# A graph network layer on one core: node stages spread over 4.5 group slots instead of 11, and a written-out order for the last two tiles

## The diff under test

Each engine's slot function gets another placement of the node stages: a tile's stages lie in 4.5 slots, some ahead of the edge matmuls of a slot and some behind. `node` now takes the number of tiles back directly. The order `Z, A, B` of the last three tiles is written out for each engine after the last slot; the empty slots are gone. The wait in `d_h2b` is now on `s2_ready`. The base of one bound in the test for ordered edges is changed along with it.

```diff
         def d_h2b(dve, m):
-            dve.wait_ge(e2_done, m.n + 1)
+            dve.wait_ge(s2_ready, m.n + 1)
...
-            slots((T - 2) * GROUPS, (T - 1) * GROUPS + LAST - EARLY + 1)
+            slots((T - 2) * GROUPS, T * GROUPS)
+            last_tiles()
-        def node(stage, eng, st, later, *more):
-            m = st.back(LAG + later)
+        def node(stage, eng, st, ago, *more):
+            m = st.back(ago)
             if m.live():
                 stage(eng, m, *more)
+        Z, A, B = (Step(0, T - n) for n in (3, 2, 1))
...
# ScalarE
+            def slot(t, g):
                 if g == 0:
+                    node(a_inv2, act, t, 2)
+                    node(a_topwT, act, t, 3)
+                    node(a_h2T, act, t, 3)
                 if g == 1:
+                    node(a_xn2T, act, t, 2)
+                    node(a_first, act, t, 2)
                 if g == 2:
+                    node(a_gex2, act, t, 2)
+                    node(a_a1, act, t, 1)
+                    node(a_s2, act, t, 2)
+                    node(a_h2, act, t, 2)
...
# TensorE
-            def slot(edge_st, edge_g):
-                st, g = before_group(edge_st, edge_g, -EARLY)
+            def slot(t, g):
                 if g == 0:
-                    wait(pe, y_ready, tiles(st.n - 6))
-                    wait(pe, x2_ready, tiles(st.n - 3))
-                    node(p_third, pe, st, 4)
-                    node(p_l2, pe, st, 1)
+                    wait(pe, y_ready, t.n - 3)
+                    node(p_l2, pe, t, 2)
                 if g == 1:
-                    wait(pe, h2T_ready, tiles(st.n - 5))
-                    node(p_xnT, pe, st, 0)
-                    node(p_first, pe, st, 2)
+                    wait(pe, a1_ready, t.n - 1)
+                    node(p_xn2T, pe, t, 2)
                 if g == 2:
-                    wait(pe, a1_ready, tiles(st.n - 2))
-                    wait(pe, xn2T_ready, tiles(st.n - 3))
-                    wait(pe, h_ready, tiles(st.n - 1))
-                    node(p_l1, pe, st, 0)
-                    node(p_xn2T, pe, st, 1)
-                    node(p_h2T, pe, st, 3)
-                edge(edge_aggregate, pe, edge_st, edge_g, 0)
+                    wait(pe, h2T_ready, t.n - 2)
+                    node(p_xnT, pe, t, 1)
+                edge(edge_aggregate, pe, t, g, 0)
+                if g == 0:
+                    node(p_topwT, pe, t, 3)
+                    wait(pe, h_ready, t.n - 1)
+                    node(p_h2T, pe, t, 3)
+                    wait(pe, x2_ready, t.n - 1)
+                    node(p_third, pe, t, 3)
                 if g == 1:
-                    node(p_topwT, pe, st, 3)
+                    node(p_first, pe, t, 2)
                 if g == 2:
-                    node(p_second, pe, st, 2)
+                    wait(pe, xn2T_ready, t.n - 1)
+                    node(p_l1, pe, t, 1)
+                    node(p_second, pe, t, 2)
+            def last_tiles():
# the stages in order, with the same waits: xnT(B), l2(A), l1(B), topwT(Z), h2T(Z), third(Z), xn2T(A), l2(B),
# first(A), xn2T(B), second(A), first(B), topwT(A), h2T(A), third(A), second(B), topwT(B), h2T(B), third(B)
...
# VectorE
+            def slot(t, g):
                 edge(edge_select, dve, t, g, -1)
                 edge(sources_ahead, dve, t, g, 0)
                 edge(edge_add, dve, t, g, 1)
                 if g == 0:
+                    node(d_x2, dve, t, 2)
+                    node(d_xn2, dve, t, 2)
+                    node(d_y, dve, t, 3)
                 if g == 1:
+                    node(d_gmax, dve, t, 2)
                 if g == 2:
+                    node(d_h, dve, t, 1, lambda eng: eng.wait_ge(added, adds))
+                    node(d_gsoft, dve, t, 2)
+                    node(d_xb, dve, t, 1)
+                    node(d_gtop, dve, t, 2)
+                    node(d_h2b, dve, t, 2)
+            def last_tiles():
# edge_add(last), h(B), x2(A), xb(B), xn2(A), y(Z), x2(B), xn2(B), gmax(A), gsoft(A), gtop(A), h2b(A),
# gmax(B), gsoft(B), gtop(B), y(A), h2b(B), y(B)
```

More of the change, by code:

```diff
@@ L41 @@
 LN_EPS = 1e-5
-LAG = 2
-EARLY = 2
-LAST = 3 * 6
 PEEL = 3
@@ L677, in d_y, with supersteps @@
                                     ).then_inc(y_ready, 1)
-        def supersteps(eng, slot):
+        def supersteps(eng, slot, last_tiles):
             def slots(first, last):
@@ L692, in supersteps @@
                         slot(Step(i, par), g)
-            slots((T - 2) * GROUPS, (T - 1) * GROUPS + LAST - EARLY + 1)
-        def node(stage, eng, st, later, *more):
-            m = st.back(LAG + later)
+            slots((T - 2) * GROUPS, T * GROUPS)
+            last_tiles()
+        def node(stage, eng, st, ago, *more):
+            m = st.back(ago)
             if m.live():
                 stage(eng, m, *more)
-        def tiles(n):
-            return min(n, T) if isinstance(n, int) else n
+        Z, A, B = (Step(0, T - n) for n in (3, 2, 1))
         def edge(stage, eng, st, g, earlier):
@@ L799, in _ @@
             for g in range(GROUPS):
-                nc.gpsimd.iota(lim_i[:, :, g:g + 1], pattern=[[P, T], [0, 1]], base=0 if g >= GROUPS + 1 - EARLY else -P,
+                nc.gpsimd.iota(lim_i[:, :, g:g + 1], pattern=[[P, T], [0, 1]], base=0 if g == GROUPS - 1 else -P,
                                channel_multiplier=0).then_inc(iota_ready, 1)
@@ L812, in _ @@
             act.wait_ge(weights_landed, 16)
-            def slot(st, g):
-                st, g = before_group(st, g, -EARLY)
+            def slot(t, g):
                 if g == 0:
-                    node(a_s2, act, st, 3)
-                    node(a_gex2, act, st, 3)
+                    node(a_inv2, act, t, 2)
+                    node(a_topwT, act, t, 3)
+                    node(a_h2T, act, t, 3)
                 if g == 1:
-                    node(a_inv2, act, st, 1)
-                    node(a_h2, act, st, 3)
+                    node(a_xn2T, act, t, 2)
+                    node(a_first, act, t, 2)
                 if g == 2:
[L823 to L828, removed]
+                    node(a_gex2, act, t, 2)
[3 more added lines that the diff above has]
+            def last_tiles():
+                a_inv2(act, A)
+                a_a1(act, B)
+                a_topwT(act, Z)
+                a_h2T(act, Z)
+                a_xn2T(act, A)
+                a_inv2(act, B)
+                a_first(act, A)
+                a_xn2T(act, B)
+                a_gex2(act, A)
+                a_s2(act, A)
+                a_h2(act, A)
+                a_first(act, B)
+                a_topwT(act, A)
+                a_h2T(act, A)
+                a_gex2(act, B)
+                a_s2(act, B)
+                a_h2(act, B)
+                a_topwT(act, B)
+                a_h2T(act, B)
             act.wait_ge(flag_ready, 1)
             with act.If(act.value_load(ordered[0:1, 0:1], min_val=0, max_val=1) != 0):
-                supersteps(act, slot)
+                supersteps(act, slot, last_tiles)
             with act.Else():
@@ new lines, in last_tiles @@
+            def last_tiles():
+                pe.wait_ge(h2T_ready, T - 3)
+                p_xnT(pe, B)
+                pe.wait_ge(y_ready, T - 3)
+                p_l2(pe, A)
+                pe.wait_ge(xn2T_ready, T - 2)
+                p_l1(pe, B)
+                p_topwT(pe, Z)
+                pe.wait_ge(h_ready, T)
+                p_h2T(pe, Z)
+                pe.wait_ge(x2_ready, T - 1)
+                p_third(pe, Z)
+                pe.wait_ge(a1_ready, T)
+                p_xn2T(pe, A)
+                pe.wait_ge(y_ready, T - 2)
+                p_l2(pe, B)
+                p_first(pe, A)
+                p_xn2T(pe, B)
+                p_second(pe, A)
+                p_first(pe, B)
+                p_topwT(pe, A)
+                p_h2T(pe, A)
+                pe.wait_ge(x2_ready, T)
+                p_third(pe, A)
+                p_second(pe, B)
+                p_topwT(pe, B)
+                p_h2T(pe, B)
+                p_third(pe, B)
@@ L876, in _ @@
             with pe.If(pe.value_load(ordered[0:1, 0:1], min_val=0, max_val=1) != 0):
-                supersteps(pe, slot)
+                supersteps(pe, slot, last_tiles)
             with pe.Else():
@@ L927, in _, with last_tiles @@
             dve.wait_ge(flag_ready, 1)
[L929 to L934, removed]
+            def slot(t, g):
+                J, b = t.group(g)
+                edge(edge_select, dve, t, g, -1)
+                edge(sources_ahead, dve, t, g, 0)
+                edge(edge_add, dve, t, g, 1)
                 if g == 0:
[L936 to L939, removed]
+                    node(d_x2, dve, t, 2)
+                    node(d_xn2, dve, t, 2)
+                    node(d_y, dve, t, 3)
                 if g == 1:
-                    node(d_xn2, dve, st, 1)
+                    node(d_gmax, dve, t, 2)
+                if g == 2:
```

(23 more changed lines are left out.)

## The program it belongs to

```python
# 12500 nodes of 256 features, 212500 edges sorted by dst, all float32
xn = layernorm(x)
agg = segment_sum(edge_weight[:, None] * xn[src], dst)      # the edge work
h = relu(((1 + eps) * xn + agg) @ w1 + b1)                  # the node work, from here on
x = x + h @ w2 + b2
xn2 = layernorm(x)
shared = relu(relu(xn2 @ sW1 + sb1) @ sW2 + sb2) @ sW3 + sb3
experts = [relu(relu(xn2 @ eW1[e] + eb1[e]) @ eW2[e] + eb2[e]) @ eW3[e] + eb3[e] for e in range(4)]
gates = softmax(xn2 @ gW + gb); topw = softmax(top_2(gates))
x = x + shared + sum over the two chosen experts of topw * expert
```

## The kernel as it stood

| what | value |
|---|---|
| median of 3 runs | 2237.11 us (2232.4 to 2239.84) |
| profiled execution, its own time | 2227.74 us |
| span of the profile | 2225.8 us, 48519 instructions |
| TensorE matmul (PE) busy | 1873.2 us, 84% |
| TensorE weight load (PEld) busy | 1779.5 us, 80% |
| VectorE (DVE) busy | 1223.3 us, 55% |
| ScalarE (ACT) busy | 575.0 us, 26% |
| GpSimd (POOL) busy | 1586.8 us, 71% |
| granted TensorE clock, mean | 0.897 |
| chain that ended last | POOL 52%, issue 19%, PE 17%, DVE 4%, DMA 4%, ACT 2% |

### One profiled run, no edit

One profiled execution on the slowest core, in us unless ns is written; L12 is line 12 of the kernel. 1 busy time (PEld: TensorE's weight loads), 2 busy tenths in 40 slices (PEclk: granted clock), 3 DMA queues, 4 the chain that ended last, 5 costly groups with the idle time before them and its releaser, 6 DMA issues.

```text
span 2225.8 us, 48519 instructions
## 1 busy us (share of the span) xinstructions
PE 1873.2 (84%) x13211; PEld 1779.5 (80%) x13211; DVE 1223.3 (55%) x5840; ACT 575.0 (26%) x2088; POOL 1586.8 (71%) x1671
## 2 busy tenths in 40 slices
PE   0198988888988988888889989988898888988987
PEld 0088888888888888888888888888788888888886
DVE  7534555555645555556465564655545546556454
ACT  6501222222222222222122221222222212222123
POOL 0477777777777777777777777777777777777770
PEclk9997899888888898899899898989989989899899
DMA  9633444444444444444444444444444444444441
GB/s 360 238 116 112 124 127 125 119 125 119 127 118 126 126 120 124 120 124 127 118 126 125 119 126 118 125 126 119 126 121 123 127 118 126 120 124 126 119 125 30
DMA packets 126843, 287.47 MB, mean 129 GB/s; under 512 B 31808, under 2 KB 69568, under 8 KB 126688
## 3 DMA queue, kind: packets, MB, share of 16 engines
q0 software_dynamic: 79728, 217.82, 34.2%
q1 hardware_dynamic: 45072, 56.48, 7.7%
q10 hardware_dynamic: 2016, 12.85, 1.4%
HBM read 261.33 MB, written 25.69 MB: 129 GB/s over the span
## 4 chain that ended last, share of the span: by engine, by line
POOL 52%; issue 19%; PE 17%; DVE 4%; DMA 4%; ACT 2%; POOLq 1%; DVEq 0%; ACTq 0%
POOL rows L276 52%; PE p_agg L397 9%; DMA rows<-xn,idx 3%; ACT agg L342 2%; PE p_E L566 2%; PE p_A L669 1%; PE p_C L524 1%; PE p_E L562 1%; PE p_A L664 1%; PE p_A L460 1%; DVE sel L389 1%; PE p_A L666 1%; POOLq L233 1%; PE p_B L518 1%; DVE agg L890 0%
## 5 line engine op out<-in xcount | busy, mean ns | idle before, releaser
L276 POOL DMA_INDIRECT rows<-xn,idx x1661 | 1584.5, 954 | 584.6 <-issue 490.7
L397 PEld LDWEIGHTS p_agg<-sel,rows 128*128 128x128 f32 x6644 | 877.7, 214 | 288.6 <-issue 249.5
L397 PE MATMUL p_agg<-sel,rows 128*128 128x64 f32 x6644 | 902.6, 299 | 238.8 <-DMA rows<-xn,idx 169.5
L389 DVE TENSOR_SCALAR sel<-iota_f,relc,wc 128x64 f32<-128x64 f32 x1661 | 406.0, 336 | 33.6 <-issue 18.5
L473 DVE TENSOR_TENSOR agg<-p_A,xt 128x256 f32 (+1 forms) x98 | 41.6, 425 | 379.8 <-PE p_A L460 379.8
L363 DVE COPY idx<-src_i 128x6 int32 (+3 forms) x293 | 56.0, 192 | 315.8 <-PE p_agg L397 315.8
L574 ACT ACTIVATE s2T<-p_E,wpk 128x128 f32<-128x128 f32 x98 | 36.0, 367 | 625.5 <-PE p_E L566 625.5
L524 PE MATMUL p_C<-xn2T,wpk 128*128 128x128 f32 x1568 | 193.0, 277 | 0.0
L524 PEld LDWEIGHTS p_C<-xn2T,wpk 128*128 128x128 f32 x1568 | 185.0, 194 | 0.0
L416 DVE TENSOR_TENSOR agg<-p_agg,agg 128x128 f32 x293 | 84.9, 290 | 127.5 <-issue 115.4
L566 PE MATMUL p_E<-wpk,e1T 128*128 128x64 f32 x784 | 138.5, 339 | 0.0
(11 more groups left out here) (103 smaller groups left out, 1984.2 us busy)
## 6 DMA issues: line engine op xcount, KB each, us to landing
rows<-xn,idx POOLq DMA_INDIRECT x1661
agg<-in_x SPq DMA_DIRECT2D x14, 896.0 KB, 7.9
xn<-agg ACTq DMA_DIRECT2D x14, 896.0 KB, 8.0
xnt<-xn SPq DMA_DIRECT2D x98, 128.0 KB
xt<-in_x SPq DMA_DIRECT2D x98, 128.0 KB
out<-y SPq DMA_DIRECT2D x98, 128.0 KB
wpk<-in_packed SPq DMA_DIRECT2D x1, 2315.0 KB, 13.0
src_i<-in_src SPq DMA_DIRECT2D x1, 833.0 KB, 11.1
```

The costliest lines, as they stand in the source:

```text
L276: nc.gpsimd.indirect_dma_start(rows[:, st.par, k, :], None, xn, bass.IndirectOffsetOnAxis(idx[:, st.par, k:k + 1], 0)).then_inc(rows_lande ...
L389: last = nc.vector.tensor_scalar(sel[:, g, k - K0[g], :], iota_f[:], relc[:, k:k + 1], wc[:, k:k + 1], ALU.is_equal, ALU.mult)
L397: last = nc.tensor.matmul(bank_[:, c * WIN:(c + 1) * WIN], rows[:, st.par, K0[g] + k, c * P:(c + 1) * P], sel[:, g, k, :], start=(k == 0), ...
```

## Expected

The prediction took GpSimd's gathers to bound the kernel up to the last edge block, so only the drain could move: 11.3 + 1 + 1.5, about 14 us, from 2237.11 to 2223 us, with a range of 2213 to 2238.

## Measured

Change in run time: -0.41%.

The kernel after takes 2227.5 us (median of 6 runs, 2224.19 to 2230.47), the kernel before beside it 2236.03 us (6 runs, 2232.4 to 2240.25). The ratio is 0.9959, 95% interval 0.9947 to 0.9972: 8.5 us less, where 14 were forecast. The profiled executions stand 3.5 us apart (2224.19 and 2227.74 us).

What follows compares the result with a forecast made beforehand.

Steps and rivals of the forecast that it cites:

- the direction: Whole kernel: faster by over 0.3%, chance 0.78; within 0.3% 0.11; slower by over 0.3% 0.11.
- GpSimd sets the rate of the loop: Loop up to the last edge block: bound by GpSimd's 1661 gathers, 1.25 us a gather, 2075 us.
- The fear that a tile's stages, packed closer, would make TensorE too slow: Loop: new waits of 2.8 us a tile outrun TensorE's spare 2.4, giving 2261 us; slower by over 0.3%: chance 0.11.
- the new placement leaves the loop as it is: Loop: the change alters no gather and no matmul, so its rate should stay and only the drain can move.
- The size of the drain: After the last edge matmuls: the drain of 48.1 us should lose 11.3 + 1 + 1.5, about 14 us.
- rounds of 10 and 8 us: Drain: the two rounds left, 10.9 and 7.9 us before, estimated at 10 and 8, a gain of 1.
- One round of 11.3 us: Drain: one of the four rounds of the second expert layer falls away, 11.3 us.
- the last stretch: Drain, from the last start of the second expert layer to the end: 13.2 us should lose about 1.5.
- The sum: Whole kernel: 11.3 + 1 + 1.5, about 14 us less, from 2237.11 to 2223 us.

## Review

### Why the forecast had the direction and not the size

**The main cause.** A tile now passes through its node stages in 4.5 slots, so behind the last edge matmuls the second expert layer still has to run for three tiles where it had to for four. The profiles show this drain, from the last edge matmul to the end, fall from 48.1 to 38.5 us, 9.6 us, and to 35.4 in a second profile of the kernel after. Drained through ordinary empty slots in place of the order written out by hand, the new placement took 2226.2 us where the kernel before took 2232.9 beside it; with the written-out order it is 2227.5 against 2236.0. So most of the gain is the shorter span of a tile, and these runs cannot tell what the written-out order adds. With the addition of b2 left out of both kernels, which takes away the collisions told below, the old placement took 2226.5 us and the new one 2211.8; their gathers differed by 1.6 us, so most of the 14.7 lies behind them.

**That GpSimd sets the rate of the loop** held. Its gathers are issued one behind the other every 1.25 us in both kernels, and it waited for TensorE 2.7 us in all after the change, 6.1 before. The fear that a tile's stages, packed closer, would make TensorE too slow for its 2.4 us to spare did not come true.

**That therefore the new placement leaves the loop as it is** is the step that failed. The forecast looked at whether GpSimd would be kept waiting, and not at whether its gathers would themselves take longer. The new order puts VectorE's addition `xt + b2` onto the starts of gathers: 39 gathers took more than 1.1 us where 5 did, their busy time rose from 1584.5 to 1590.7 us, and the last gather began 6.1 us later. Two runs show the cause. Without the addition no gather was that long, the busy time fell to 1580.1 us and the kernel took 2211.8 us. With the addition kept and only moved ahead of the gate softmax, the busy time was 1581.7 us and the kernel took 2214.4 us, against 2223.4 us for the unmoved one on the same chip. So it was no wait, but the place of one 0.43 us instruction, that gave back 6.1 of the 9.6 us of the drain. That the loss stayed below the gain, so that the direction came out as forecast, was luck: the forecast had no term for it. With the addition elsewhere the kernel is 18.8 us faster than the one before, which took 2233.2 beside it.

The Trainium skill says in "SBUF — State Buffer", section "Who interferes with whom", that a VectorE instruction with two inputs in SBUF contends with a GpSimd instruction that reads SBUF, and that one with at most one SBUF input, outside the two-port modes, does not. The trace of the kernel after agrees on both for VectorE's additions: the gathers met by `xt + b2`, with two SBUF inputs, lost up to 0.22 us each, and those that began during additions as long with an input in PSUM lost nothing. Some gathers that began during the layer norm's `xn<-agg,nmean,inv`, a `tensor_scalar` with one large SBUF input, did lose up to 0.13 us in the profiles of this case; in which mode it ran no run here shows.

**The size of the drain** was forecast as 34.5 us: 4.8 to the second expert layer of T-3 (the third tile from the end), rounds of 10 and 8 us from there to the same layer of T-2 and of T-1, and 11.7 to the end. It measured 5.0 + 13.4 + 9.7 + 10.4 = 38.5. One round of 11.3 us did fall away, but the first of the two left was sized wrongly: the forecast took it from the old rounds of 10.9 us, while in the new order the second layer, the third layer of T-3, a layer norm and the first expert layer stand in it one behind the other, 13.4 us in both profiles of the kernel after. The last two terms differ with the granted clock: 9.7 and 10.4 where it was 0.82 over both, 8.0 and 9.0 where it stayed at 1.00. In that full-clock profile the drain is 35.4 us, close to the 34.5, but by luck: the first round is 3.4 us over its estimate and the last stretch 2.7 under.

**The sum.** 14 us were forecast, all in the drain. The profiles give 9.6 less 6.1. The medians give 8.5. The difference of some 5 us between the two is open: timed executions of the kernel before are slower than its profiled ones by 5 to 8 us, those of the kernel after by 3.4, and the two profiles of the kernel before are alike. Timed once more beside each other, the two kernels took 2233.2 and 2223.4 us, 9.8 apart. A drain that meets a lower clock is one candidate, argued and not shown for those runs: the old placement without the addition had such a drain in its profile, 54.1 us, and its ten times spread from 2223.8 to 2233.3 us with hardly a collision in its trace.

### What to carry to other kernels

When one engine issues without a pause and so sets the rate, check two things in every change of order: whether it waits, and whether its instructions get longer; the second shows in the busy and mean-ns columns while the idle column stays as it was. In a loop locked to such an engine a collision can recur tile after tile, so the place of one short instruction of another engine can be worth as much as a restructured drain, and moving it is cheap to try. A drain's length goes by how many tiles are in flight when the feeding engine stops; shorten the span of a tile first, and reorder by hand after that.

### What the runs showed of the hardware

- A gather by GpSimd (`DMA_INDIRECT`, 0.95 us) took up to 0.25 us longer when it began while a VectorE `tensor_tensor` of 128x256 f32 with both inputs in SBUF (0.43 us) was running. Starting 0.09 us after the addition had begun, it lost 0.21 us, less than the 0.34 us that the addition still had to run. Begun 0.09 us before the addition, it lost nothing.
- The two engines also met at a `tensor_scalar` of 128x256 f32 with one large tensor in SBUF (`xn<-agg,nmean,inv`, 0.41 us): a gather that began 0.15 us after it took 1.08 us (the kernel before without the addition of b2), and the `tensor_scalar` itself took up to 0.64 us when it began 0.42 to 0.53 us after a gather's start (the kernel before).
- In the kernel after the addition met the gathers at the same few places, tile after tile. From its 41st to its 60th tile the addition began 0.75 to 1.17 us after the start of a gather, 11 of 20 times at 1.16 or 1.17 of the 1.25 us between starts, while in the kernel before it was spread from 0.18 to 1.19.
- The granted clock in a drain differs between executions of the same program: 0.80 and 1.00 from 2205 to 2213 in two profiles of the kernel after, whose drains took 38.5 and 35.4 us.
